# One program for four stages: the Q/K/V stage's first chunk inside the first FFN, the first scores inside the first maxima

### Which function is being tuned?

```python
def ffn(x, w_gate, w_up, w_down):
    h = silu(x @ w_gate) * (x @ w_up)
    return sparsify_2to4(h) @ w_down      # of each 4 hidden values the 2 largest in size are kept

def attn(x, Wq, bq, Wk, bk, Wv, bv, Wo, bo):
    q, k, v = rope(x @ Wq + bq), rope(x @ Wk + bk), x @ Wv + bv
    return softmax(causal(q @ k.T / sqrt(8))) @ v @ Wo + bo

x = x + 0.5 * ffn(layernorm(x), w_gate, w_up, w_down)
x = x + attn(layernorm(x), Wq, bq, Wk, bk, Wv, bv, Wo, bo)
x = x + 0.5 * ffn(layernorm(x), w_gate, w_up, w_down)
```

### What was edited?

All stages become one program with tensors placed by hand in SBUF (`Region`, `Homes`); the first FFN, the Q/K/V stage, the attention and the second FFN are run engine by engine with no boundary. The Q/K/V stage uses the first FFN's `NormedChunks` as its chunks 4 to 7. The first FFN gets a `follower`, whose work it calls in its last blocks: the Q/K/V weights' parts, the first chunk's units 0 and 1 and its values, the second chunk's statistics and normalising, and its transposes. Statistics and inverse deviations of later chunks are taken chunk by chunk, and GpSimd's fills of the regrouped tensors run between the chunks. The tables of cosines and sines hold one batch instead of two. Groups 0 and 1 are loaded, and group 0 copied for the scores, before the stage ends. The first group's scores begin among its own maxima, one more unit (`LEAD_IN`) is led in, and its value products come before the loop; the last chunk's last two low parts are taken among the first maxima.

```diff
     # the first FFN, each engine's last blocks
-        stage(CHUNKS - 1, 1, multiply=False, more=False)
+        stage(CHUNKS - 1, 1, multiply=False, more=bool(follower))
         stage(CHUNKS - 1, 1, hidden=False)
         stage(CHUNKS, 0, hidden=False)
+        if follower:
+            pe.wait_ge(h_ready, CHUNKS * BLKS * J)
+            follower.first_units(pe)
         stage(CHUNKS, 1, hidden=False)
+        if follower:
+            follower.second_tiles(pe)
+            pe.wait_ge(y_added, CHUNKS)
...
         stage(0, 1, add=False)
+        if follower:
+            follower.low_weights(dve)
...
-        stage(CHUNKS - 1, 0, more=False)
-        stage(CHUNKS - 1, 1, add=False, more=False)
+        stage(CHUNKS - 1, 0, more=bool(follower))
+        stage(CHUNKS - 1, 1, add=False, more=bool(follower))
...
         last_low_part(J - 1)
+        if follower:
+            follower.second_chunk(dve)
         add_down(CHUNKS - 1)
...
     # the Q/K/V stage
+    def first_units(pe):
+        pe.wait_ge(w_lo_ready, 1)
+        unit(pe, 0, 0)
+        values(pe, 0)
+        unit(pe, 0, 1)
+
+    def second_tiles(pe):
+        pe.wait_ge(v_ready, 1)
+        normed.transpose(pe, FIRST + 1)
+
+    def tensor(pe):
+        unit(pe, 0, 2)
+        for c in range(1, CHUNKS):
+            for u in range(UNITS):
+                unit(pe, c, u, more=(c + 1 < CHUNKS))
+                if u == 0:
+                    values(pe, c)
...
+    def first_half(dve, c, last):
+        if not last:
+            normed.statistics(dve, FIRST + c + 1)
+        turn(dve, c, 0)
+        if c:
+            lo_part(dve, c - 1, 2)
+        take_values(dve, c)
+        if not last:
+            normed.normalise(dve, FIRST + c + 1)
+
+    def second_half(dve, c, last):
+        turn(dve, c, 1)
+        lo_part(dve, c, 0)
+        if not last:
+            for k in range(KT):
+                normed.low_parts(dve, FIRST + c + 1, k)
+        turn(dve, c, 2)
+        if not last:
+            lo_part(dve, c, 1)
+
+    def second_chunk(dve):
+        dve.wait_ge(tables_loaded, 4 * 16)
+        first_half(dve, 0, False)
+
+    def vector(dve):
+        second_half(dve, 0, False)
+        for c in range(1, CHUNKS):
+            first_half(dve, c, c == CHUNKS - 1)
+            second_half(dve, c, c == CHUNKS - 1)
...
     # GpSimd: between = fill_m(0); causal and fill_m(1); fill_s(0)
+        for c in range(CHUNKS):
+            if c + 1 < CHUNKS:
+                normed.inverse_deviation(pool, FIRST + c + 1)
+            chunk(c)
+            if c < CHUNKS - 1:
+                between[c](pool)
...
     # the DMA queue
+        FIRST_BATCH = T // N
+        for c in range(FIRST_BATCH):
+            store(c)
+        group_rows.wait_stored(sp, FIRST_BATCH)
+        for g in range(2):
+            sp.wait_ge(group_rows.filled, 2 * g + 2)
+            group_rows.load_m(sp, g)
+        for c in range(FIRST_BATCH, CHUNKS):
+            store(c)
+            if c == FIRST_BATCH:
+                group_rows.copy_s(sp, 0)
+
+    def banks_free(pe, bank):
+        if bank == "m":
+            pe.wait_ge(v_ready, CHUNKS)
+            pe.wait_ge(by_ready, (CHUNKS - 1) * UNITS + 1)
+        else:
+            pe.wait_ge(by_ready, CHUNKS * UNITS)
...
     # the attention
+    LEAD_IN = 1
+    LAST_PARTS = {3: 1, 11: 2}
+    S_FROM = ITEMS.index(("turn", 0)) + 13
...
         pe.sem_inc(pv_done, len(probs))
+        banks_free(pe, "m")
+        heads = 0
         for i in range(len(ITEMS)):
             m_item(0, i)
+            if i >= S_FROM and (i - S_FROM) % 2 == 0 and heads < AHEAD * QPK:
+                if heads == 0:
+                    banks_free(pe, "s")
+                s_head(0, heads // QPK, heads % QPK)
+                heads += 1
         for i in range(FIRST_ITEMS):
             m_item(1, i)
-            if i < AHEAD * QPK:
-                s_head(0, i // QPK, i % QPK)
+            if heads < (AHEAD + LEAD_IN) * QPK:
+                s_head(0, heads // QPK, heads % QPK)
+                heads += 1
+        for u in range(LEAD_IN):
+            value_unit(0, u)
         for g in range(GROUPS):
             group(g)
...
                 if m == MU_HALF + 1:
                     join_maxima(g, 0)
+                if g == 0 and m in LAST_PARTS:
+                    last_parts(dve, LAST_PARTS[m])
...
-        run(nc, ctx, attention, ffn2)
+        run(nc, ctx, ffn1, qkv, attention, ffn2)
```

More of the change, by code:

```diff
@@ L447, in scalar @@
         stage(0, 1)
+        if follower:
+            act.wait_ge(w_loads.ready, len(w_loads.loads))
+            follower.high_weights(act)
         for c in range(1, CHUNKS - 1):
@@ L451, in scalar @@
         stage(CHUNKS - 1, 0)
-        stage(CHUNKS - 1, 1, more=False)
+        stage(CHUNKS - 1, 1, more=bool(follower))
         stage(CHUNKS, 0, hidden=False)
@@ L580, in gpsimd @@
         low_parts(0, 0)
-        for c in range(1, CHUNKS - 1):
-            normed.inverse_deviation(pool, c + 1)
+        for c in range(1, CHUNKS):
+            if c + 1 < CHUNKS or follower:
+                normed.inverse_deviation(pool, c + 1)
             low_parts(c - 1, 1)
             low_parts(c, 0)
-        low_parts(CHUNKS - 2, 1)
-        low_parts(CHUNKS - 1, 0)
     def sync(sp):
@@ L601, in sync, with qkv_programs @@
             sp.wait_ge(stored, CHUNKS * 16)
-        else:
-            sp.wait_ge(y_added, CHUNKS)
+        if follower:
+            sp.wait_ge(w_loads.ready, len(w_loads.loads))
     return Programs(tensor, scalar, vector, gpsimd, sync)
-def qkv_phase(nc, x, ident, w_raw, raw_loaded, bias_cols, bv_row, cos_t, sin_t, q_rows, k_rows, v, group_rows):
+def qkv_programs(nc, ctx, x, normed, FIRST, w_raw, raw_loaded, bias_cols, bv_row, cos_t, sin_t, q_rows, k_rows, v, group_rows, region, qk_ps, between):
     N = 512
@@ new lines, in sb, with sem @@
+    def sb(name, shape, dt):
+        return region.take(f"qkv_{name}", shape, dt)
+    def sem(name):
+        return ctx.enter_context(nc.semaphore(f"qkv_{name}"))
+    TPC, KT = normed.TPC, normed.KT
+    w_hi, w_lo = (sb(f"w_{n}", list(w_raw.shape), F32R) for n in ("hi", "lo"))
+    biases = sb("biases", [P, 2 * UNITS], F32)
+    bv = sb("bv", [P, KV], F32)
+    T = group_rows.T
+    cos = sb("cos", [P, T], F32)
+    sin = sb("sin", [P, T], F32)
+    by_cos = sb("by_cos", [P, UNITS, N], F32)
@@ new lines, in qkv_programs @@
+    by_sin = sb("by_sin", [P, UNITS, N], F32)
+    turned = sb("turned", [P, UNITS, N], F32)
+    rest = sb("rest", [P, UNITS, N], F32)
+    parts = sb("parts", [P, UNITS, 3, N], BF16)
+    v_ps = normed.xt_ps[:, 0, :TPC * KV].rearrange("p (t c) -> p t c", t=TPC)
+    tables_loaded = sem("tables_loaded")
+    w_hi_ready = sem("w_hi_ready")
+    w_lo_ready = sem("w_lo_ready")
+    qk_done = sem("qk_done")
+    v_done = sem("v_done")
+    by_ready = sem("by_ready")
+    turned_ready = sem("turned_ready")
@@ new lines, in qkv_programs, with unit @@
+    hi_ready = sem("hi_ready")
+    rest_ready = sem("rest_ready")
+    mid_ready = sem("mid_ready")
+    lo_ready = sem("lo_ready")
+    v_ready = sem("v_ready")
+    PARTS = 3
+    stored = group_rows.stored
+    def unit(pe, c, u, more=True):
+        n = FIRST + c
+        if c:
+            pe.wait_ge(by_ready, (c - 1) * UNITS + u + 1)
+        if u == UNITS - 1 and more and c:
+            pe.wait_ge(v_ready, c + 1)
+            normed.transpose(pe, n + 1)
+        for k in range(KT):
+            cols = [slice((2 * u + which) * P, (2 * u + which + 1) * P) for which in range(2)]
+            last = normed.products(pe, n, k, [[part[:, k, col] for part in (w_hi, w_lo)] for col in cols],
+                                   [ps[:] for ps in qk_ps[u]], first_use=(u == 0))
+            if k == 0 and u == UNITS - 1:
+                last.then_inc(normed.xt_used, 1)
+        last.then_inc(qk_done, 1)
@@ new lines, in values @@
+    def values(pe, c):
+        col = 2 * UNITS * P
+        for t in range(TPC):
+            rows = slice(t * P, (t + 1) * P)
+            n = 0
+            for k in range(KT):
+                for ws, xs in ((w_hi, normed.xt_hi), (w_lo, normed.xt_hi), (w_hi, normed.xt_lo)):
+                    last = pe.matmul(v_ps[:, t, :], xs[:, k, rows], ws[:, k, col:col + KV],
+                                     start=(n == 0 and t == 0), stop=(n == 3 * KT - 1), skip_group_check=True)
+                    n += 1
+        last.then_inc(v_done, 1)
@@ new lines, in low_weights, with scalar, high, mid @@
+    def low_weights(dve):
+        dve.wait_ge(w_hi_ready, 1)
+        dve.tensor_tensor(w_lo[:], w_raw, w_hi[:].bitcast(F32), ALU.subtract).then_inc(w_lo_ready, 1)
+    def scalar(act):
+        def high(c, u):
+            n = c * UNITS + u
+            act.wait_ge(turned_ready, n + 1)
+            act.wait_ge(stored[u][0], 16 * c)
+            act.activation(parts[:, u, 0, :], turned[:, u, :], ACT.Copy).then_inc(hi_ready, 1)
+        def mid(c, u):
+            act.wait_ge(rest_ready, c * UNITS + u + 1)
```

(150 more changed lines are left out.)

329 lines of the change are left out of this document (62 added, 267 removed).

### What did one profiled run look like?

One profiled execution on the slowest core, in us unless ns is written; L12 is line 12 of the kernel. 1 busy time (PEld: TensorE's weight loads), 2 busy tenths in 40 slices (PEclk: granted clock), 3 DMA queues, 4 the chain that ended last, 5 costly groups with the idle time before them and its releaser, 6 DMA issues.

```text
span 876.5 us, 15678 instructions
## 1 busy us (share of the span) xinstructions
PE 793.7 (91%) x5119; PEld 467.0 (53%) x5168; DVE 742.4 (85%) x1896; ACT 489.3 (56%) x953; POOL 272.1 (31%) x340
## 2 busy tenths in 40 slices
PE   4899997679657999999999999999999899999985
PEld 3788886667512333333333333333333358888875
DVE  3999989777779898888888899888998259999996
ACT  6444343123304777777787777777777644443441
POOL 1153335146631122321222211253325210434250
PEclk9999999879958999999999999999999999999998
DMA  7000000126840122311323112531133100000001
GB/s 278 1 1 1 1 1 0 54 81 216 269 128 25 49 75 76 85 38 43 76 77 73 47 34 76 148 98 40 44 81 78 26 12 2 1 24 1 25 1 48
DMA packets 32769, 53.35 MB, mean 61 GB/s; under 512 B 3664, under 2 KB 19920, under 8 KB 31280
## 3 DMA queue, kind: packets, MB, share of 16 engines
q1 hardware_dynamic: 32624, 52.28, 21.2%
q10 hardware_dynamic: 64, 0.07, 0.0%
HBM read 21.99 MB, written 15.47 MB: 43 GB/s over the span
## 4 chain that ended last, share of the span: by engine, by line
PE 54%; DVE 8%; ACT 5%; issue 4%; PEld 1%; PEldq 0%; another core or an unknown queue 0%; DVEq 0%; ACTq 0%
PE att_o_ps L1311 15%; PE att_m_ps L1281 14%; PE att_s_ps L1295 13%; ACT att_probs L1402 4%; PE ffn_gate L218 4%; PE ffn_up L218 3%; PE ffn_y_ps L362 3%; PEld ffn_y_ps L362 1%; DVE att_scratch L1354 1%; DVE ffn_hs L492 1%; PE out_y_ps L1086 1%; DVE att_maxima L1357 1%; DVE ffn_h L510 1%; DVE ffn_pair_min L471 1%; DVE ffn_pair_max L470 1%
## 5 line engine op out<-in xcount | busy, mean ns | idle before, releaser
L1402 ACT ACTIVATE att_probs<-att_s_ps 128x512 f32<-128x512 f32 (+1 forms) x640 | 307.6, 555 | 107.7 <-PE att_s_ps L1295 90.7
L1354 DVE CUSTOM_DVE_ANT_0 att_scratch<-att_m_ps,att_causal 128x512 bf16<-128x512 f32 (+3 forms) x512 | 234.3, 485 | 29.9 <-PE att_m_ps L1281 26.0
L1281 PE MATMUL att_m_ps<-mk,mq 128*128 128x512 bf16 (+3 forms) x737 | 231.1, 334 | 24.1 <-PEq L625 11.4
L1295 PE MATMUL att_s_ps<-sq,sk 128*128 128x512 bf16 (+3 forms) x750 | 212.2, 328 | 7.5 <-ACT att_probs L1402 4.2
L1357 DVE TENSOR_REDUCE att_maxima<-att_m_ps 128x1 f32<-128x512 f32 x256 | 175.9, 687 | 12.0 <-PE att_m_ps L1281 10.7
L1311 PE MATMUL att_o_ps<-att_probs,att_vs 128*32 128x512 f32 (+3 forms) x1536 | 157.0, 496 | 0.4
L1454 POOL TENSOR_SCALAR_AFFINE_SELECT att_probs<-att_probs 128x512 f32<-128x512 f32 x128 | 79.3, 637 | 242.2 <-ACT att_probs L1402 242.2
L1281 PEld LDWEIGHTS att_m_ps<-mk,mq 128*128 128x128 bf16 x768 | 73.0, 98 | 122.4 <-DVE att_maxima L1354 49.5
L1295 PEld LDWEIGHTS att_s_ps<-sq,sk 128*128 128x128 bf16 x768 | 71.1, 97 | 115.1 <-ACT att_probs L1402 77.0
L568 POOL TENSOR_TENSOR ffn_hs_lo<-ffn_hs,ffn_hs_hi 128x512 fp32r<-128x512 f32 x56 | 90.3, 1637 | 128.8 <-ACT ffn_hs_hi L410 128.8
L432 ACT ACTIVATE ffn_a<-ffn_h 128x512 f32<-128x512 f32 x64 | 40.5, 633 | 104.4 <-DVE ffn_h L510 104.4
(11 more groups left out here) (122 smaller groups left out, 1185.1 us busy)
## 6 DMA issues: line engine op xcount, KB each, us to landing
q_rows<-qkv_parts SPq DMA_DIRECT2D x24, 384.0 KB, 3.4
mq<-q_rows SPq DMA_DIRECT2D x16, 576.0 KB
sq<-mq SPq DMA_DIRECT2D x16, 576.0 KB
k_rows<-qkv_parts SPq DMA_DIRECT2D x12, 192.0 KB, 2.9
mk<-k_rows SPq DMA_DIRECT2D x16, 144.0 KB
sk<-mk SPq DMA_DIRECT2D x16, 144.0 KB
sq<-att_shift_t SPq DMA_DIRECT2D x128, 2.0 KB
out_num<-att_sums SPq DMA_DIRECT2D x128, 16.0 KB
```

Of the source, the lines that this page charges most:

```text
L1281: pe.matmul(m_ps[bank][:, :n], mq[g % 2][:, h, t * P:(t + 1) * P], mk[g % 2][:, kc * N:kc * N + n], start=True, stop=True).then_inc(m_done, 1)
L1295: last = pe.matmul(s_ps[(u * QPK + h) % S_BANKS][:, at:at + w], sk[g % 2][:, kb * P:(kb + 1) * P], sq[g % 2][:, h, qc * N + q0:qc * N + q0 ...
L1354: dve.tensor_tensor_reduce(out=scratch[bank][:, :n], in0=m_ps[bank][:, :n], in1=causal[:, N - n:], scale=1.0, scalar=LOWEST, op0=ALU.add, ...
L1402: act.activation(probs[u % len(probs)][:, h, SPAN[u]], s_ps[(u * QPK + h) % S_BANKS][:, SPAN[u]], ACT.Exp, scale=SCALE).then_inc(exp_done, 1)
```

### How fast was the old version?

| what | value |
|---|---|
| median of three runs | 877.55 us (877.5 to 877.78) |
| the profiled execution: time, span | 878.18 us, 876.5 us |
| TensorE products (PE) | 793.7 us busy, 91% |
| VectorE (DVE) | 742.4 us busy, 85% |
| ScalarE (ACT) | 489.3 us busy, 56% |
| GpSimd (POOL) | 272.1 us busy, 31% |
| mean granted TensorE clock | 0.968 |

### What did the forecast say?

It took TensorE's waits in three places before the attention's steady part as the time to regain, with the attention loop unchanged: 22 - 3 - 4 + 8.5 + 5, about 28 us, giving 849 us, between 839 and 861.

### Did it help?

The edit saved 1.4% of the run time.

The kernel after takes 865.47 us (median of four runs, 864.22 to 866.08) against 877.66 us before (877.5 to 878.29): a ratio of 0.9858, 95% interval 0.9841 to 0.9875. The forecast was 849 us. The profiled execution of after has a span of 863.5 us, 13.0 us under the 876.5 us of before.

A forecast was written before the change was run, and what follows sets the result against it.

The forecast's parts named there:

- TensorE's hole: First FFN's last blocks, TensorE busy 13.20 of 20 us; two first-chunk units placed there, part of the 22 us term.
- the delay of that FFN's end: Statistics, normalising and low parts added to the first FFN's VectorE-bound end; forecast cost 3 us.
- The pace of the later chunks: Q/K/V stage: statistics and fills moved between the later chunks; forecast cost about 4 us over three chunks.
- its strongest rival: Fills and extra loads stretch each later chunk by 10 us, late stores delay first groups: about 882 us; slower given 0.03.
- The early scores: First maxima: scores, exponentials and first value products inside them bring the full rate about 5 us sooner.
- The stage boundary: Between Q/K/V and attention: TensorE's 11.42 us standstill shrinks to about 3, a gain of 8 to 9 us.
- From the last write of x to the first chunk's third rotation: Start of the Q/K/V stage: third rotation some 9 us after x's last write instead of 31, a gain of 22 us.
- The five misses: The sum's five terms: gain 22 at Q/K/V start, delay 3, chunk pace 4, boundary gain 8.5, early scores 5 us.
- the two gains: Q/K/V start, third rotation sooner after x's last write, 22 us; attention start, no stage boundary, 8.5 us.

### Why was the prediction wrong?

The prediction said faster, which it was, but by 28 us, and 12 us were measured; 865.47 us lies above the range of 839 to 861.

**The main cause: the first chunk's products were not in the hole.** The prediction let two of the first chunk's three Q/K/V units run in TensorE's hole at the end of the first FFN, and put the delay of that FFN's end at 3 us. That is the step that failed. The call stands in the program behind the last chunk's first down projection. That projection cannot start before VectorE has added the third chunk's sums, at 157.7 us, which is also where the hole ends. So TensorE stood idle from 151.7 to 157.73 (6.01 us, 6.80 before), ran the projection to 166.06, the new products to 174.34, and the last down projection behind them, to 180.2, although VectorE had its inputs ready at 167.19. x was last written at 180.33 instead of 167.47: 12.9 us later, not 3. With the new products moved in front of that projection and nothing else changed, TensorE was busy 19.74 of 20 us there instead of 13.93, x was written at 172.69, and the kernel took 858.84 us instead of 865.47. So 7.6 of the 12.9 us are the place of the call. It is worth 6.9 us of the kernel's time, the largest part of the 16.5 us by which the forecast was missed. The other 5.2 us are work added on VectorE, for the last write then has no wait in front of it. The 3 us forecast were too little for that as well: the statistics and the normalising that they were to cover, at 1.39 and 2.22 us, already come to 3.6.

TensorE ran its products in the order of the program: the last down projection began 7.2 us after its last input was there, right behind the new products. The Trainium skill says so too ("TensorE: Matmul & The Clock Gate", "Step-by-step: what each phase is for": the products "stay in program order", and only weight loads are pulled ahead). The trace agrees, with these 7.2 us.

**The pace of the later chunks: right kind, half the size.** The forecast allowed 4 us for the statistics and fills that moved between the later chunks; from the first chunk's third rotation to the fourth chunk's they cost 8.9 us (38.48 to 47.38). That is 3 us a step, between the 1.3 of the forecast and the 10 of its strongest rival. What the forecast did not price is what waits behind a fill on GpSimd: the inverse deviation stood there, and VectorE's normalising waited 1.84 and 2.70 us for it. With the inverse deviation put ahead of the fill the wait went, but normalising then ran beside the fill, rose from 2.32 to 3.96 us, and only 2.2 of the 6.6 us lost over the first two of the three steps came back. With the two large fills moved into a wait of GpSimd 4.3 came back, and with the statistics put back into the first chunk as well the two steps took 27.83 us, against 28.17 before the change and 34.81 after it. In that kernel the loads of the first two groups ran beside the stores too, at the end of these two steps, without stretching them. The third step still took 2.3 us more than before; the trace shows GpSimd's fill for the scores in its way, and no run tested that.

**The early scores: hardly on the path.** They were priced at 5 us, from TensorE's and ScalarE's idle time in the first maxima. From the first maximum to the first copied value sums the gain was 0.8 us (40.86 to 40.10), and with the early scores undone alone the kernel took 866.54 us, 0.9 us more by the ratios, which is not clear of the noise. In the first group's maxima VectorE is busy 24.41 of 24.80 us, with or without early scores (24.48 of 24.80). Behind them it has 2.3 us to spare without them (busy 14.80 of 17.11 us), of which they took 1.6; an idle engine beside a full one gives back no more than the full one waits for it. Two low parts of the last chunk, 0.69 us each, also moved into the first group's maxima, which are 1.0 us longer than before the change (24.87 us, from 235.48 to 260.35, against 23.91, from 247.75 to 271.66).

**What held.** The stage boundary cost what was forecast: from the last rotation to the first maximum 10.97 us became 1.69, a gain of 9.3 where 8.5 was put. From the last write of x to the first chunk's third rotation 30.8 us became 6.1, 24.8 where 22 was put. From the first copied sums on, the two kernels take 587.89 and 587.92 us.

The five misses add up: 9.9 us too little for the delay of x and 4.9 for the pace, 4.2 too much for the scores, less 2.8 and 0.8 too little for the two gains, together some 15.5 us, the difference between the forecast sum of 28.5 and the 13.0 us of the spans. The moves that brought back 6.9 us (the products) and 5.8 us (fills and statistics, by the ratios) were not run together.

### What carries over to other kernels?

A hole in an engine is filled only by work that stands in its program ahead of what the hole waits for: find the instruction that ends the hole in the trace, and check on which side of it the new work is called. Work put behind it delays all that follows, and here most of all the product on which the next stage hung. Price a move by the engine that is full in that stretch and by what its instructions do beside their new neighbours, not by the idle time of the engine that takes the work.

### What did the runs show of the hardware?

Normalising on VectorE (128x256, fp32, SBUF to SBUF) can be held up by what GpSimd does at the same time. Of the sixteen such instructions of the Q/K/V stage before the change, the shortest took 395 ns, the median was 407, and the longest took 4,075 ns:

```profile
L181 DVE TENSOR_SCALAR qkv_xn<-x,qkv_mean_var,qkv_rstd x16: 395/407/4075, 173.9 to 221.2; 128x256 f32<-128x256 f32 x16
```

The longest began at 173.91, while GpSimd filled four tensors one behind the other from 173.83 to 178.45, and ended at 177.99, 0.15 us behind the third fill. In the kernel after, each group of four has one instruction of about 1.3 us beside GpSimd's work on 128x512 fp32 values: the one that began at 195.02 ended at 196.37, and GpSimd's rotation sum had run from 194.96 to 196.22. Where none of the four was held, a group took 1.37 us (in the kernel without the early scores); with one held in this way, 2.26 to 2.32 (in the kernel after); beside fills of 1.80 and 0.53 us and the sum behind them, 3.96 us (with the inverse deviation ahead of the fill). So such an instruction does not share the time with a fill or a sum, but seems to be held until GpSimd's instruction, or a row of them, ends. The Trainium skill tells of this in general ("GPSIMD Engine Reference", "Key points": GpSimd shares its SBUF interfaces with VectorE, with contention for VectorE's instructions in a two-port mode or with two SBUF inputs); the trace agrees that there is contention, and which of these two cases this is no run here shows.

TensorE's clock fell in the hole. After the idle 6.01 us the down projection's products start 0.21 us apart until 163.2, and then 0.12 us apart, the lower and the higher of its two levels; the granted clock was 0.92 from 140 to 160 us and 0.83 from 160 to 170. With the hole filled it was 1.00 in both, and that projection's products started 0.12 us apart from the first. The idle time thus also cost some 2.6 us in the projection behind it: from its first product to its last it took 8.21 us (157.73 to 165.94), and the next one, of the same size, 5.63 us (174.34 to 179.97).
